# Attention of a four-layer graph network on eight cores: a second f16 tile, three PSUM regions, softmax sums moved to GpSimd

**Trace summary.** One profiled execution on the slowest core, in us unless ns is written; L12 is line 12 of the kernel. 1 busy time (PEld: TensorE's weight loads), 2 busy tenths in 40 slices (PEclk: granted clock), 3 DMA queues, 4 the chain that ended last, 5 costly groups with the idle time before them and its releaser, 6 DMA issues. The chain is left out here.

```text
span 937.7 us, 15625 instructions; the slowest of 8 cores (927.4 to 937.7 us)
## 1 busy us (share of the span) xinstructions
PE 860.2 (92%) x6000; PEld 524.4 (56%) x6000; DVE 782.3 (83%) x1216; ACT 661.7 (71%) x774; POOL 297.4 (32%) x176
## 2 busy tenths in 40 slices
PE   2789999873989999999999999999949999999998
PEld 2689998761434444444444444444525665766787
DVE  4888958998999999999999999999487765868852
ACT  2788966985778888999888899888254152444640
POOL 2334310002525344434434444344120113323420
PEclk9999999755999999999999999999959999999999
DMA  8398625461787777988888887777050001203001
GB/s 224 101 285 268 226 92 179 145 182 65 249 269 241 227 242 246 292 247 248 251 256 243 269 254 251 228 224 246 9 124 1 23 2 68 91 23 114 1 24 68
DMA packets 59033, 159.29 MB, mean 170 GB/s; under 512 B 5584, under 2 KB 28624, under 8 KB 55376
## 3 DMA queue, kind: packets, MB, share of 16 engines
q1 hardware_dynamic: 56368, 154.11, 51.0%
q0 software_dynamic: 2592, 4.20, 3.4%
HBM read 145.51 MB, written 16.97 MB: 173 GB/s over the span
## 5 line engine op out<-in xcount | busy, mean ns | idle before, releaser
L1413 PE MATMUL c_p_u<-c_masked,wh 128*128 128x512 f32 x904 | 398.6, 598 | 5.9 <-DVE c_masked L1658 5.9
L1413 PEld LDWEIGHTS c_p_u<-c_masked,wh 128*128 128x128 f32 x904 | 171.4, 191 | 212.4 <-issue 196.0
L1362 POOL TENSOR_TENSOR c_acc<-c_acc,c_prob 128x1024 f32<-128x1024 f32 x48 | 136.6, 2845 | 188.7 <-ACT c_prob L1508 137.6
L1508 ACT ACTIVATE c_prob<-c_y,exp_bias,bend_sign 128x1024 f32<-128x1024 f32 x128 | 156.2, 1231 | 21.4 <-DVE c_masked L1658 12.3
L1645 DVE SCALAR_TENSOR_TENSOR c_y<-c_p_e,line_scale,c_y 128x1024 f32<-128x1024 f32 x127 | 157.0, 1266 | 10.3 <-ACT c_y L1490 9.7
L1658 DVE TENSOR_TENSOR c_masked<-c_prob,adjr 128x1024 f32<-128x1024 f32 x128 | 159.7, 1267 | 0.4 <-issue 0.4
L1490 ACT ACTIVATE c_y<-eb,relu_bias,relu_scale 128x1024 f32<-128x1024 f32 x125 | 152.4, 1232 | 1.6
L1362 POOL TENSOR_TENSOR c_acc<-c_prob 128x1024 f32<-128x1024 f32 x16 | 42.6, 2664 | 60.4 <-ACT c_prob L1508 60.4
L1362 DVE TENSOR_TENSOR c_acc<-c_acc,c_prob 128x1024 f32<-128x1024 f32 x48 | 58.5, 1219 | 1.0 <-ACT c_prob L1508 0.9
L2020 POOL TENSOR_TENSOR adjr<-adjr,d_kept 128x1024 f32<-128x1024 f32 x16 | 40.0, 2516 | 56.4 <-DMA adjr<-in_adj 56.2
L1545 ACT ACTIVATE c_us<-c_p_u 128x1024 f32<-128x1024 f32 x26 | 26.6, 1024 | 23.4 <-PE c_p_u L1413 23.4
(11 more groups left out here) (477 smaller groups left out, 1752.1 us busy)
## 6 DMA issues: line engine op xcount, KB each, us to landing
adjr<-in_adj_t SPq DMA_DIRECT2D x128, 512.0 KB, 6.8
wh<-wh_dram SPq DMA_DIRECT2D x14, 1024.0 KB, 9.9
wh_dram<-d_adjt SPq DMA_DIRECT2D x10, 1024.0 KB, 6.5
d_zx<-in_x SPq DMA_DIRECT2D x8, 1024.0 KB, 8.9
eb<-e_dram SPq DMA_DIRECT2D x16, 512.0 KB, 5.6
adjr<-in_adj SPq DMA_DIRECT2D x16, 512.0 KB, 3.3
c_rinv_all<-z_dram SPq DMA_DIRECT2D x15, 512.0 KB, 4.9
b_tb<-tau_dram SPq DMA_DIRECT2D x9, 512.0 KB, 4.8
```

The source lines that it names most:

```text
L1362: e.tensor_tensor(acc[:, b % 2, :], first, prob[:, g % PR, :], ALU.add).then_inc(acc_done, 1)
L1413: mm = e.matmul(p_u[:, o, half(h)], w, p, start=(t == 0 and n < 2), stop=(t == T - 1 and n >= len(terms) - 2), skip_group_check=True)
L1508: e.activation(prob[:, g % PR, :], y[:, g % YR, :], ACT.Exp, bias=shift[:, t, b:b + 1], scale=sg[:, t:t + 1]).then_inc(exp_done, 1)
```

**Starting point.**

| what | value |
|---|---|
| median of three executions (lowest to highest) | 936.02 us (935.47 to 937.64) |
| profiled execution, its slowest core | span 937.7 us |
| spans of the eight cores | 927.4 to 937.7 us |
| mean granted TensorE clock, core 0 to core 7 | 0.952 to 0.959 |
| busy share of the span: TensorE, VectorE, ScalarE, GpSimd | 92%, 83%, 71%, 32% |
| of the stretch 450 to 500 us (attention): TensorE, VectorE, ScalarE, GpSimd | 50.00, 47.20, 45.41, 21.28 us |
| granted clock and DMA share of that stretch | 1.00, 0.84 |
| mean of one inversion on VectorE (`invert`), of one copy of e on ScalarE (`place_e`), attention | 0.557, 1.005 us |
| the last 198 us (the other layers): TensorE, VectorE | 192.49, 127.09 us |

**Computes.**

```python
def _L0_gnn_ref(h, adj, W, a1, a2, g1, b1, g2, b2, g3, b3):
    Wh = jnp.einsum('bnf,of->bno', h, W)
    ei = Wh @ a1
    ej = Wh @ a2
    att = ei[:, :, None] + ej[:, None, :]
    att = _bn(att, g1, b1)                       # a scale and an offset per row i
    att = jnp.where(att >= 0, att, 0.2 * att)
    att = _bn(att, g2, b2)
    att = jax.nn.softmax(att, axis=2)            # sums over all nodes
    att = att * adj
    h_prime = jnp.einsum('bij,bjo->bio', att, Wh)
    h_prime = _bn(h_prime, g3, b3)               # over all graphs and nodes
    return jax.nn.elu(h_prime)

# --- layer 0 (adj_preln) ---
h = jnp.maximum(_layernorm(x, axis=-1), 0.0)
x = x + _L0_gnn_ref(h, adj, ...)
# three more layers, of the core's own two graphs here
```

**Patch.**

- Tile 5 joins tile 1 in f16 halves (graphs 1 to 15), with a `high` on ScalarE and a `low` on VectorE. In the front block, tiles 1 and 5 form one pair, which then has no plain part.
- The copy of e to PSUM (`place_e`) is gone; `logits` reads e from SBUF. The PSUM tile is now a third region beside the two of `c_p_u`; the halves of the graphs rotate through the three. `take` is gone: `norm` reads PSUM.
- Products of tiles 0 to 2 are ordered half by half.
- All seven additions of a graph run on GpSimd.
- The inverses are stored and spread from ScalarE's queue, at fixed places among its activations, and used in the graph that follows.
- Rings: PR 4, MR 6; two halves of finished graphs are held (UR) instead of four. Loads of e and Wh are issued at other places. The orders of all engines are new and the same for every graph.

```diff
-SPLIT = (1,)
+SPLIT = (1, 5)
...
     def first_bends(e):
-        nodes["banks_taken"](e)
         e.wait_ge(ahead["e_loaded"][0], 16)
-        e.activation(p_e[:], ahead["eb"][0][:], ACT.Copy).then_inc(e_placed, 1)
...
-    PR, YR, MR, HALF = 3, 3, 4, 512
-    LAG = 4
+    PR, YR, MR, UR, HALF = 4, 3, 6, 2, 512
+    REGIONS, AHEAD = 3, 3
...
-        us = [sb(f"c_us{q}", [P, KD, N], F32) for q in range(2)]
+        us = sb("c_us", [P, UR, N], F32)
...
-        u_of = lambda b: early["own"][b] if b < OWN else us[b % 2]
+        u_of = lambda b, o: early["own"][b][:, o, :] if b < OWN else us[:, (b * KD + o) % UR, :]
...
+        regions = [p_u[:, 0, :], p_u[:, 1, :], p_v[:]]
+        region = lambda b, o: regions[(b * KD + o) % REGIONS]
...
-            def spread_inverse(b):
-
-                e.wait_ge(rows_ready, b + 1)
-                e.dma_start(z_dram[b].rearrange("t n -> (t n)").rearrange("(a n) -> a n", n=ZN), rinv_rows[0:P:8, :]).then_inc(rows_stored, 16)
-                e.wait_ge(rows_stored, 16 * (b + 1))
-                after(e, norm_done, KD * b)
-                e.dma_start(rinv_all[:], z_dram[b].rearrange("t n -> (t n)").partition_broadcast(P)).then_inc(rinv_loaded, 16)
...
-                if t == 1 and b >= 1:
-                    spread_inverse(b - 1)
                 if g + ADJ < TILES:
                     e.wait_ge(mask_done, g + 1)
                     load_adj(g + ADJ)
-                if t == T - 1 and b + 2 < B:
-                    e.wait_ge(relu_done, g + 1)
-                    e.wait_ge(e_placed, b + 1)
-                    load_e(b + 2)
+                if t == 3 and 1 <= b < B - 1:
+                    e.wait_ge(y_done, b * T)
+                    load_e(b + 1)
...
-                if t == 4 and 1 <= b < B - 1:
+                if t == 6 and 1 <= b < B - 1:
                     e.wait_ge(pv_done, b * T)
                     load_wh(b + 1)
...
-            for i in range(B + LAG):
-                add(i - 1, 6)
+            for i in range(B):
                 add(i, 1)
                 add(i, 2)
+                add(i, 3)
                 add(i, 4)
+                add(i, 5)
+                add(i, 6)
+                add(i, 7)
...
+            def product(b, t, o):
                 g = b * T + t
+                if t == 0 and o == 0:
+                    after(e, wh_loaded[b % 2], (b // 2) * 16)
                 if t == 0:
-                    after(e, wh_loaded[b % 2], (b // 2) * 16)
+                    after(e, norm_done, b * KD + o - REGIONS + 1)
                 if is_split(g):
...
+                    mm = e.matmul(region(b, o)[:, half(h)], w, p, start=(t == 0 and n < 2), stop=(t == T - 1 and n >= len(terms) - 2),
+                                  skip_group_check=True)
...
+            for b in range(B):
+                for o in range(KD):
+                    for t in range(AHEAD):
+                        product(b, t, o)
+                products(b, 3)
+                products(b, 4)
+                products(b, 5)
+                sums(b)
+                products(b, 6)
+                if b == B - 1:
                     spread_last()
-                products(i - 2, 7)
-                products(i - 1, 0)
-                products(i - 1, 1)
-                products(i - 1, 2)
-                products(i - 1, 3)
-                products(i - 1, 4)
+                products(b, 7)
...
-            def place_e(b):
-                if not 1 <= b < B:
-                    return
-                e.wait_ge(e_loaded[b % 2], (b // 2 + 1) * 16)
-                after(e, y_done, b * T)
-                e.activation(p_e[:], eb[b % 2][:], ACT.Copy).then_inc(e_placed, 1)
...
-            def take(b, o):
...
-                e.activation(u_of(b)[:, o, :], p_u[:, o, :], ACT.Copy).then_inc(u_taken, 1)
...
+            def store_inverse(b):
+
                 if not 0 <= b < B - 1:
                     return
+                e.wait_ge(rows_ready, b + 1)
+                e.dma_start(z_dram[b].rearrange("t n -> (t n)").rearrange("(a n) -> a n", n=ZN), rinv_rows[0:P:8, :]).then_inc(rows_stored, 16)
+
+            def spread_inverse(b):
+
+                if not 0 <= b < B - 1:
+                    return
+                e.wait_ge(rows_stored, 16 * (b + 1))
+                after(e, norm_done, KD * b)
+                e.dma_start(rinv_all[:], z_dram[b].rearrange("t n -> (t n)").partition_broadcast(P)).then_inc(rinv_loaded, 16)
+
+            def spread_taken():
+                e.wait_ge(last_spread, 1)
+                e.wait_ge(norm_done, KD * (B - 1))
+                e.activation(rinv_all[:], p_v[:], ACT.Copy).then_inc(last_taken, 1)
+
+            for b in range(B):
+                exp(b, 0)
+                squares(b - 2, 1)
+                relu(b, 2)
+                exp(b, 1)
+                relu(b, 3)
+                exp(b, 2)
+                high(b, 1)
+                relu(b, 4)
+                exp(b, 3)
+                store_inverse(b - 1)
+                relu(b, 5)
+                exp(b, 4)
+                spread_inverse(b - 1)
+                relu(b, 6)
+                exp(b, 5)
+                relu(b, 7)
+                exp(b, 6)
+                high(b, 5)
+                relu(b + 1, 0)
+                squares(b - 1, 0)
+                exp(b, 7)
+                relu(b + 1, 1)
+            squares(B - 2, 1)
+            spread_taken()
+            for o in range(KD):
+                squares(B - 1, o)
...
-                e.wait_ge(e_placed, b + 1)
-                e.scalar_tensor_tensor(y[:, g % YR, :], p_e[:], al[:, t, b:b + 1], y[:, g % YR, :],
+                e.scalar_tensor_tensor(y[:, g % YR, :], eb[b % 2][:], al[:, t, b:b + 1], y[:, g % YR, :],
...
+                n = b * KD + o
+                e.wait_ge(*((u_first, b + 1) if o == 0 else (pv_done, (b + 1) * T)))
                 if b == B - 1:
                     e.wait_ge(last_taken, 1)
...
+                else:
+                    e.wait_ge(rinv_loaded, 16 * (b + 1))
+                if n - UR >= OWN * KD:
+                    e.wait_ge(square_done, n - UR - KD + 1)
                 if b == 0:
-                    e.tensor_tensor(u_of(b)[:, o, :], u_of(b)[:, o, :], rinv_all[:], ALU.mult).then_inc(norm_done, 1)
+                    e.tensor_tensor(u_of(b, o), region(b, o), rinv_all[:], ALU.mult).then_inc(norm_done, 1)
                 else:
-                    e.tensor_tensor_reduce(u_of(b)[:, o, :], u_of(b)[:, o, :], rinv_all[:], 1.0, 0.0, ALU.mult, ALU.add,
+                    e.tensor_tensor_reduce(u_of(b, o), region(b, o), rinv_all[:], 1.0, 0.0, ALU.mult, ALU.add,
                                            sum3[:, o, b - 1:b]).then_inc(norm_done, 1)
...
-            for i in range(4, B + LAG):
-                mask(i - 1, 1)
-                logits(i - 1, 3)
-                logits(i - 1, 4)
-                low(i - 1, 1)
-                mask(i - 1, 2)
-                add(i - 1, 3)
-                mask(i - 1, 3)
-                logits(i - 1, 5)
-                logits(i - 1, 6)
-                logits(i - 1, 7)
-                mask(i - 1, 4)
-                norm(i - 2, 0)
-                add(i - 1, 5)
-                mask(i - 1, 5)
-                logits(i, 0)
-                logits(i, 1)
-                mask(i - 1, 6)
-                add(i - 1, 7)
-                norm(i - 2, 1)
-                invert(i - 1)
-                logits(i, 2)
-                mask(i - 1, 7)
-                mask(i, 0)
+            for b in range(B):
+                logits(b, 1)
+                mask(b, 0)
+                logits(b, 2)
+                mask(b, 1)
+                invert(b - 1)
+                logits(b, 3)
+                mask(b, 2)
+                low(b, 1)
+                logits(b, 4)
+                mask(b, 3)
+                logits(b, 5)
+                mask(b, 4)
+                norm(b - 1, 0)
+                logits(b, 6)
+                mask(b, 5)
+                norm(b - 1, 1)
+                if b == 1:
+                    first_centre()
+                logits(b, 7)
+                mask(b, 6)
+                low(b, 5)
+                logits(b + 1, 0)
+                mask(b, 7)
+            invert(B - 1)
+            for o in range(KD):
+                norm(B - 1, o)
```

More of the change, by code:

```diff
@@ L271, in parts_free @@
         e.wait_ge(wh_done, B * G)
-    def banks_taken(e):
-        e.wait_ge(low_done, B)
     def a_products(e):
@@ L323, in nodes_programs @@
                 weight_parts=weight_parts, columns=columns, h_values=h_values, turned_high=turned_high, take=take,
-                banks_taken=banks_taken, parts_free=parts_free, a_products=a_products, turn=turn, ef=ef, wh_pair=wh_pair, wh_low=wh_low)
+                parts_free=parts_free, a_products=a_products, turn=turn, ef=ef, wh_pair=wh_pair, wh_low=wh_low)
     return step
@@ L370, in tables_programs @@
     pms = banks["turned"][0].rearrange("p k n -> p (k n)").rearrange("p (b t c) -> p b t c", b=B, t=T)
```

(208 more changed lines are left out.)

32 lines of the change are left out of this document (1 added, 31 removed).

**Estimate beforehand.** The prediction took TensorE, waiting 1.3 us a graph for norm against 0.88 us saved, to bound the attention stage. From 936 us it added 6 for that and took 2 off for the front: 940 us, between 921 and 962.

**Effect.** Change in run time: +15.1%.

The changed kernel takes 1088.62 us in the median of four executions (1076.33 to 1113.27), against 936.17 us for the kernel before in the same comparison. So the changed kernel takes 1077.4 us, a ratio of 1.151 (95% interval 1.148 to 1.155), 141 us slower. The forecast was 940 us, with a range up to 962.

A forecast was written before the change was run, and what follows sets the result against it.

The forecast's parts named there:

- The step that failed: Attention stage, engine loads: VectorE about 2.3 us less, GpSimd at seven additions of 2.84 us, 20 us a graph, which fits.
- TensorE as the bound, plus a wait in a loop: Attention stage: TensorE alone needs 26.6 us a graph and waits 1.3 us more for norm; 6 us more in all.
- The loop: Graph b's first product needs norm(b-1, 0) within 11.7 us of the sums; norm is done at 13.0, TensorE waits 1.3 us.
- The mis-sized term: Spread of the inverses on ScalarE's queue: goes at 7.0, lands at 11.8, an estimated 4.8 us against 5.4 before.
- The store's 3 us: Store of the inverses on a queue without adjacency loads ahead: estimated 3 us to land against 6.0 before, and covered.
- 13 us less if TensorE stayed full: Graphs 1 to 15: tile 5 in f16 halves saves TensorE 0.88 us each, 15 x 0.88 = 13 us.
- The front, 2 us less: Front: a copy of e of 1.0 us and the wait for PSUM ahead of the first relu go, 2 us off.
- the spread lands in time, 923 us: Strongest other side: spread lands within 3.5 us, norm is in time, TensorE stays full, 936 - 13 = 923 us.
- both transfers stay slow, 960 us: Store and spread stay at 6.0 and 5.4 us: the loop costs over 2 us a graph more, time nears or passes 960.

**Why the prediction was wrong.**

**The main cause, which the prediction did not have.** An operation of VectorE with both large inputs in SBUF and an addition on GpSimd exclude each other: whichever starts second stands still until the first is done, and the standstill is recorded as its duration. The change moved three more additions per graph to GpSimd. It also changed the eight logits of a graph: they had read the row e from PSUM and were the one place where an addition could run beside VectorE for nothing, and they became operations with two SBUF inputs. Logits went from 1265 to 2006 ns, the masks from 1254 to 1744, the f16 subtraction from 1214 to 2284, while norm, now reading PSUM, took 1.21 us. VectorE became full (49.89 of 50 us), a graph went from 27.4 to 36.2 us, and the attention stage grew by 141 us. With GpSimd's additions cut to 8 columns in the changed kernel the time fell from 1077.4 to 958.8 us, and all three operations were back at 1.22 to 1.27 us. In the kernel before, nothing but the place of e moved from PSUM to SBUF cost 106 us (1043.6), and nothing but the three additions moved to GpSimd cost 47 us (984.8). In the changed kernel, logits from PSUM alone gave back 104 us (972.9). So the place of e is the larger part and the additions the smaller.

The Trainium skill, page "SBUF — State Buffer", section "Who interferes with whom", states that a VectorE instruction with two SBUF inputs contends with a GpSimd instruction that reads SBUF, as its second input comes through the read interface that the two engines share. The same section calls the contention on the shared ports an exclusive lock. The traces agree: a mask issued at 459.07 under an addition that ended at 461.36 itself ended at 462.45, 1.1 us behind it, and took 3.38 us.

**The step that failed: "VectorE loses three additions and gains one subtraction, about 2.3 us less; GpSimd goes to seven additions of 2.84 us, 20 us a graph, which fits".** It added up busy times as if an operation kept its price next to any neighbour, and it put the move of e from PSUM to SBUF at nothing for VectorE: the copy of e was counted only as work that ScalarE loses. By that sum VectorE needed 23.6 us a graph; it took 36. The trace of before held the warning: GpSimd's additions lasted 2.37 us in some places and 3.07 to 3.21 in others, and the long ones had begun under a mask and ended with a pair of logits from PSUM.

**TensorE as the bound, plus a wait in a loop.** The prediction said that TensorE waits for norm, and norm for the store and spread of the inverses through ScalarE's queue, and that this costs slightly more than the 0.88 us a graph that the second f16 tile saves: 940 us. In the changed kernel this did not bind. VectorE was full and stood 0.2 us ahead of norm between 400 and 640 us, so that TensorE's waits for norm, 21.3 us there, were waits for a late VectorE. The loop came to light once the additions were short, and so it is a real but smaller cause: that kernel took 958.8 us, and with norm made not to wait for the spread as well, 931.6. The loop thus costs 27 us, against the 1.3 x 15 = 20 us that the forecast gave it. The mis-sized term is the spread, for which 4.8 us to landing was an estimate: with short additions its median was 5.5 to 6.3 us by core, and 6.4 between 400 and 640 us on the slowest core (5.2 in the changed kernel). TensorE waited 2.9 us a graph for norm on that core, and 1.0 to 1.8 on the other seven; the time is that of the slowest. The store's 3 us was about right: 3.0 with short additions, 1.7 in the changed kernel.

**What the f16 tile and the regions are worth.** The forecast had 13 us less if TensorE stayed full. With the additions short and norm not waiting for the spread, the kernel was 0.8% faster than before, 7 us. That run leaves out work, so it stands for the change without its two faults and is not a version of it. It still held a third wait, of ScalarE for e: cores on which it was 27 to 30 us took 910.0 to 914.9 us, those on which it was 48 to 51 took 925.1 to 927.9. That the wait makes the whole difference is not shown. The saving of 0.88 us a tile itself was not tested alone.

**The front, 2 us less:** this is not seen. By the first product of the attention stage the eight cores stand at 220.3 to 227.9 us before (median 222.9) and at 220.4 to 226.8 after (median 222.7).

**The alternatives that the prediction named** (the spread lands in time, 923 us; both transfers stay slow, 960 us) did not come up: both varied only the transfers. The range spread one mechanism's uncertainty and left out another one's.

**What to carry to other kernels.**

Before work goes to GpSimd, or an operand of a VectorE operation moves from PSUM to SBUF, count for both engines the operations that have two SBUF inputs. Here an addition of 2.4 us on GpSimd blocked VectorE by about 1.8 to 2.0 us when it lay beside such operations, and by nothing when VectorE read one operand from PSUM. A copy of a shared operand to PSUM of 1.0 us a graph was worth 106 us over 16 graphs. Look at the smallest and largest duration of a group and not only at its mean: here two prices for one shape (1.21 and 3.38 us) were the sign that one engine waited for the other, and an engine that was recorded as busy for 49.89 of 50 us was in part standing still.

**What the runs showed of the hardware that was not expected.**

- The exclusion covers all three forms with two SBUF inputs that were used here: scalar_tensor_tensor (1.27 to 2.27 us in the mean), tensor_tensor (1.22 to 2.10 us) and the custom multiply-and-sum of norm (1.22 to 1.64 us, in the kernel before with all additions on GpSimd, where norm reads SBUF).
- A 4 KB store took 6.0 us to land on the sync queue among the adjacency loads. On ScalarE's queue it took 1.7 us in the changed kernel, where the adjacency loads themselves landed sooner (4.6 us against 7.6), and 3.0 and 3.7 us in the two kernels with short additions, where they took 5.5 and 6.9. The 512 KB spread took 5.4 us on the sync queue, and 5.2, 6.4 and 7.5 us on ScalarE's in the same three kernels, so it gained nothing from the other queue.
- Beside TensorE's gaps stood a lower clock. Between 300 and 650 us TensorE was busy for 48.7 to 50 of each 50 us before, at a granted clock of 1.00, and for 37.2 to 42.3 after, at 0.84 to 0.95. Single f32 products, 592 ns in the median in both, took up to 697 ns before and 1222 after from 300 to 640 us. Over the whole span the mean granted clock fell from 0.953 to 0.906, and TensorE's busy time rose from 860 to 899 us although 120 of its 904 f32 products in the attention had become 180 f16 ones.
- With short additions and norm not waiting, one core of each pair of neighbours (0 and 1, 2 and 3, 4 and 5, 6 and 7) took 910.0 to 918.1 us and the other 924.5 to 930.7, in each of five executions; which of the two it was changed. Why is open.
